# A graph network on one core: an own order for the first four steps, and dummy transposes of the identity on TensorE

## The edit

Each operation becomes a small function of its group (`do_w0(n)`, `do_xh0(n)`, ...), and each engine calls them in an order of its own for the first steps; from k = 4 to 27 a loop has the order of before, and the last steps follow it. The loads are issued in another order; the convolution's, the gates' and the message's weights have semaphores of their own. The split is done in six pieces (`do_whi0` to `do_whi5`, `do_wlo0` to `do_wlo5`) that are spread over the first steps. `w_raw` takes the place of buffers that are used later, and the message's weights have a tile `w_ms`. Ahead of and between the first groups' products TensorE gets `do_warm(n)`: n transposes of the identity into a bank that nothing reads.

```diff
         @block.sync
-                if k == -3:
-                    load(0, 0)
-                    load_first()
-                    load_constants()
-                if -3 <= k < NG - 4:
-                    load(k + 4, s % 2)
-                if k == -3:
-                    load_weights()
+            do_lda(1)
+            do_ldx(1)
+            do_lda(2)
+            do_ldfirst()
+            do_ldx(2)
+            do_ldb(1)
+            do_ldb(2)
+            do_ldconsts()
+            do_ldconv()
+            do_lda(3)
+            do_lda(4)
+            do_ldx(3)
+            do_ldgates()
...
         @block.scalar
-                if k == -1:
-                    act.wait_ge(S["w_sum_made"], 1)
-                    nc.scalar.activation(w_hi[:], w_raw[:, 0:N_SPLIT], ACT.Copy).then_inc(S["weights_hi"], 1)
+            def do_whi1():
+                act.wait_ge(S["loads_weights"], 2 * 16)
+                nc.scalar.activation(w_hi[:, W_CONV2:W_CONV2 + TAPS:2], w_raw[:, W_CONV2:W_CONV2 + TAPS:2], ACT.Copy).then_inc(S["weights_hi"], 1)
...
+            do_bb(1)
+            do_xh0(1)
+            do_h0t(1)
+            do_u0(1)
+            do_bb(2)
+            do_z1a(1)
+            do_whi0()
+            do_z1t(1)
+            do_whi1()
+            do_xh0(2)
+            do_self1(1)
+            do_whi2()
+            do_h0t(2)
+            do_spa(1)
...
         @block.tensor
+            def do_warm(n):
+                pe.wait_ge(S["ident_made"], 2)
+                for i in range(n):
+                    nc.tensor.transpose(GZ[:, i % G], ident[:], ident[:])
+
+
+            do_warm(40)
+            do_h0p(1)
+            do_w0(1)
+            do_warm(2)
+            do_a0(1)
+            do_warm(64)
+            do_z1p(1)
+            do_warm(3)
+            do_w1n(1)
+            do_w1(1)
+            do_a1(1)
+            do_h0p(2)
+            do_w0(2)
+            do_warm(4)
+            do_a0(2)
+            do_warm(44)
+            do_a2(1)
+            do_warm(5)
+            do_w2(1)
+            do_warm(6)
+            do_z1p(2)
+            do_warm(7)
+            do_w1n(2)
+            do_w1(2)
+            do_a1(2)
+            do_htp(1)
+            do_msg(1)
...
```

More of the change, by code:

```diff
@@ L280, in graph_net, with wait @@
         x_stored = (S["x_stored_0"], S["x_stored_1"])
-        def wait(eng, sem, n):
+        def wait(eng, sem, n, each=1):
             if n > 0:
[L286 to L294, removed]
+                eng.wait_ge(sem, each * min(n, NG))
         block = ctx.enter_context(nc.Block())
@@ L313, in load_constants @@
                     sp.dma_start(dst, src).then_inc(S["loads_consts"], 16)
[L314 to L329, removed]
@@ new lines, in _ @@
+            do_ldx(6)
+            do_ldx(7)
+            do_ldb(6)
+            do_st(1)
+            do_st(2)
+            do_ldb(7)
+            for k in range(4, 28):
+                do_ldx(k + 4)
+                do_lda(k + 4)
+                do_ldb(k + 4)
+                do_st(k - 1)
+            do_ldx(32)
+            do_lda(32)
+            do_ldb(32)
+            do_st(27)
+            do_st(28)
+            do_st(29)
+            do_st(30)
+            do_st(31)
+            do_st(32)
@@ new lines, in _ @@
+            do_rs2(5)
+            do_he(4)
+            do_q1(6)
+            do_crs(6)
+            do_ho(4)
+            do_rs3(5)
+            for k in range(4, 28):
+                do_rsd(k + 4)
+                do_rs0(k + 4)
+                do_x2b(k + 2)
+                do_rs2(k + 2)
+                do_q1(k + 3)
+                do_crs(k + 3)
+                do_ho(k + 1)
+                do_he(k + 1)
+                do_rs3(k + 2)
+            do_rsd(32)
+            do_rs0(32)
+            do_x2b(30)
@@ new lines, in _ @@
+            do_spa(1)
+            do_spe(1)
+            do_spl(1)
+            do_bb(3)
+            do_u0(2)
+            do_whi3()
+            do_h2(1)
+            do_xh0(3)
+            do_z2t(1)
+            do_z1a(2)
+            do_z1t(2)
+            do_whi4()
+            do_xh3(1)
+            do_self1(2)
+            do_ht(1)
+            do_hthi(1)
+            do_spa(2)
+            do_spe(2)
+            do_h0t(3)
+            do_spl(2)
+            do_c1(1)
+            do_c1hi(1)
@@ new lines, in _ @@
+            do_hil(1)
+            do_whi5()
+            do_hir(1)
+            do_u0(3)
+            do_pea(1)
+            do_peb(1)
+            do_dlt(1)
+            do_drt(1)
+            do_h2(2)
+            do_ex(1)
+            do_cshi(1)
+            do_msg(1)
+            do_z2t(2)
+            do_bb(4)
+            do_z1a(3)
+            do_xnhi(1)
+            do_z1t(3)
+            do_xh0(4)
+            do_xh3(2)
+            do_self1(3)
+            do_xchi(1)
+            do_hthi(2)
@@ new lines, in _ @@
+            do_ht(2)
+            do_spa(3)
+            do_h0t(4)
+            do_spe(3)
+            do_spl(3)
+            do_c1(2)
+            do_c1hi(2)
+            do_ger(1)
+            do_cshi(2)
+            do_gez(1)
+            do_geln(1)
+            do_u0(4)
+            do_hil(2)
+            do_rz(1)
+            do_peb(2)
+            do_hir(2)
+            do_pea(2)
+            do_h2(3)
+            do_dlt(2)
+            do_bb(5)
+            do_z2t(3)
+            do_msg(2)
@@ new lines, in _ @@
+            do_drt(2)
+            do_z1a(4)
+            do_nea(1)
+            do_neb(1)
+            do_ex(2)
+            do_z1t(4)
+            do_xh0(5)
+            do_xh3(3)
+            do_xnhi(2)
+            do_nq(1)
+            do_hthi(3)
+            do_xchi(2)
+            do_ht(3)
+            do_self1(4)
+            do_h0t(5)
+            do_c1(3)
+            do_c1hi(3)
+            do_spa(4)
+            do_spe(4)
+            do_ger(2)
+            do_spl(4)
+            do_gez(2)
@@ new lines, in _ @@
+            do_bb(6)
+            do_u0(5)
+            do_geln(2)
+            do_msg(3)
+            do_rz(2)
+            do_pea(3)
+            do_hil(3)
+            do_cshi(3)
+            do_hir(3)
+            do_peb(3)
+            do_h2(4)
+            do_dlt(3)
+            do_xh0(6)
+            do_z2t(4)
+            do_nea(2)
+            do_neb(2)
+            do_nq(2)
+            do_drt(3)
+            do_z1a(5)
+            do_ex(3)
+            do_z1t(5)
+            do_xh3(4)
@@ new lines, in _ @@
+            do_xnhi(3)
+            do_ht(4)
+            do_hthi(4)
+            do_xchi(3)
+            do_self1(5)
+            do_h0t(6)
+            do_c1(4)
+            do_c1hi(4)
+            do_spa(5)
+            do_spe(5)
+            do_spl(5)
+            do_ger(3)
+            do_gez(3)
+            do_bb(7)
+            do_u0(6)
+            do_cshi(4)
+            do_geln(3)
+            do_msg(4)
+            do_hil(4)
+            do_hir(4)
+            do_rz(3)
+            do_peb(4)
@@ new lines, in _ @@
+            do_pea(4)
+            do_h2(5)
+            do_dlt(4)
+            do_drt(4)
+            do_ex(4)
+            do_z2t(5)
+            for k in range(4, 28):
+                do_z1a(k + 2)
+                do_nea(k - 1)
+                do_neb(k - 1)
+                do_xnhi(k)
+                do_z1t(k + 2)
+                do_nq(k - 1)
+                do_xh0(k + 3)
+                do_xh3(k + 1)
+                do_ht(k + 1)
+                do_hthi(k + 1)
+                do_self1(k + 2)
+                do_xchi(k)
+                do_h0t(k + 3)
+                do_c1(k + 1)
+                do_c1hi(k + 1)
+                do_spa(k + 2)
+                do_spe(k + 2)
+                do_ger(k)
+                do_spl(k + 2)
+                do_gez(k)
+                do_bb(k + 4)
+                do_geln(k)
+                do_u0(k + 3)
+                do_rz(k)
+                do_cshi(k + 1)
+                do_hir(k + 1)
+                do_hil(k + 1)
+                do_peb(k + 1)
+                do_pea(k + 1)
+                do_h2(k + 2)
+                do_dlt(k + 1)
+                do_drt(k + 1)
+                do_msg(k + 1)
+                do_ex(k + 1)
+                do_z2t(k + 2)
@@ new lines, in _ @@
+            do_z1a(30)
+            do_nea(27)
+            do_neb(27)
+            do_xnhi(28)
+            do_z1t(30)
+            do_nq(27)
+            do_xh0(31)
+            do_xh3(29)
+            do_ht(29)
+            do_hthi(29)
+            do_self1(30)
+            do_xchi(28)
+            do_h0t(31)
+            do_c1(29)
+            do_c1hi(29)
+            do_spa(30)
+            do_spe(30)
+            do_ger(28)
+            do_spl(30)
+            do_gez(28)
+            do_bb(32)
@@ new lines, in _ @@
+            do_geln(28)
+            do_u0(31)
+            do_rz(28)
+            do_cshi(29)
+            do_hir(29)
+            do_hil(29)
+            do_peb(29)
+            do_pea(29)
+            do_h2(30)
+            do_dlt(29)
```

(618 more changed lines are left out.)

1661 lines of the change are left out of this document (1096 added, 565 removed).

## The computation

```python
h = relu(layernorm(x));  x = x + relu(D^-1/2 (adj + I) D^-1/2 (h @ W.T + b)) * mask
h = relu(layernorm(x));  x = x + softplus(xn @ W_self + (I - A_norm) @ xn @ W_neigh)    # xn = layernorm(h)
h = relu(layernorm(x));  x = x + D^-1/2 adj D^-1/2 (h @ weight) + bias
h = relu(layernorm(x));  x = x + L3(h)
# L3: conv1 (1 tap), batch norm, relu; conv2 (17 taps), batch norm, + h, relu -> x_conv
#     s = h @ w_se.T + b_se;  A = exp(-|s_i - s_j|^2);  x_nmp = A @ relu(h @ w_msg.T + b_msg)
#     GRU cell with input [x_conv, x_nmp] and state h
```

## Where the time went without the edit

| | |
|---|---|
| time, median of 3 | 942.65 us (942.31 to 943.05) |
| the profiled execution's own time | 943.33 us |
| its span | 939.8 us |
| TensorE busy | 880.6 us (94%) |
| VectorE busy | 848.5 us (90%) |
| ScalarE busy | 801.4 us (85%) |
| GpSimd busy | 351.3 us (37%) |

### One profiled run, no edit

The page is one execution under the profiler, slowest core; times in us unless marked ns, Lnnn a source line. Parts: engine busy times, 40 slices in busy tenths (PEclk is TensorE's granted clock), DMA queues, the critical chain, the costliest instruction groups (busy, mean ns, idle before and its releaser), DMA issues.

```text
span 939.8 us, 19550 instructions
## 1 busy us (share of the span) xinstructions
PE 880.6 (94%) x6368; PEld 825.1 (88%) x6368; DVE 848.5 (90%) x3282; ACT 801.4 (85%) x1794; POOL 351.3 (37%) x302
## 2 busy tenths in 40 slices
PE   2349999999999999999999999999999999999995
PEld 1348999999999999999999999999999999999984
DVE  4588999999999999999999999999999999999754
ACT  3547999999999999999998999999999999998863
POOL 3233443443434334334443444434434334342210
PEclk9959999999999999999999999999999999999997
DMA  6111111011112110211111011111110111200000
GB/s 168 34 34 35 35 47 46 16 43 45 36 46 47 46 42 17 46 35 46 46 46 46 30 29 46 35 46 46 46 47 14 44 44 37 47 12 13 12 12 23
DMA packets 120966, 37.19 MB, mean 40 GB/s; under 512 B 70048, under 2 KB 120608, under 8 KB 120736
## 3 DMA queue, kind: packets, MB, share of 16 engines
q1 hardware_dynamic: 120864, 35.94, 16.2%
HBM read 27.54 MB, written 8.39 MB: 38 GB/s over the span
## 4 chain that ended last, share of the span: by engine, by line
PE 90%; DVE 4%; ACT 3%; SPq 1%; issue 1%; DMA 1%; POOL 0%; DVEq 0%; ACTq 0%
PE bank_conv L862 12%; PE bank_conv L863 11%; PE bank_conv L864 11%; PE bank_c L855 9%; PE bank_a L855 6%; PE bank_a L849 5%; PE bank_hn L855 3%; PE bank_rb L964 3%; PE bank_in L855 3%; PE bank_rb L855 3%; PE bank_z L862 2%; PE bank_rb L863 2%; PE bank_z L864 2%; PE bank_rb L864 2%; PE bank_rb L862 2%; PE bank_z L863 2%
## 5 line engine op out<-in xcount | busy, mean ns | idle before, releaser
L862 PE MATMUL bank_conv<-c_hi,w_hi 128*128 128x264 f32 (+1 forms) x544 | 161.1, 296 | 1.2 <-DVE c_lo L661 1.2
L863 PE MATMUL bank_conv<-c_lo,w_hi 128*128 128x264 f32 (+1 forms) x544 | 156.1, 287 | 0.0
L864 PE MATMUL bank_conv<-c_hi,w_lo 128*128 128x264 f32 (+1 forms) x544 | 155.8, 286 | 0.0
L862 PEld LDWEIGHTS bank_conv<-c_hi,w_hi 128*128 128x128 f32 x544 | 102.6, 189 | 4.3 <-DVE c_lo L661 1.6
L863 PEld LDWEIGHTS bank_conv<-c_lo,w_hi 128*128 128x128 f32 x544 | 102.4, 188 | 4.2
L385 POOL TENSOR_TENSOR rsd<-pind,neg_half 128x8 f32<-128x8 f32 x32 | 52.4, 1636 | 140.1 <-DVE pind L834 140.1
L864 PEld LDWEIGHTS bank_conv<-c_hi,w_lo 128*128 128x128 f32 x544 | 102.6, 189 | 0.0
L862 PE MATMUL bank_conv<-cs_hi,w_hi 128*128 128x256 f32 x288 | 84.8, 295 | 0.0
L602 DVE BATCH_NORM_STATS2 st<-x 128x6 f32<-128x128 f32 x384 | 83.5, 281 | 1.2
L863 PE MATMUL bank_conv<-cs_lo,w_hi 128*128 128x256 f32 x288 | 82.4, 286 | 0.0
L864 PE MATMUL bank_conv<-cs_hi,w_lo 128*128 128x256 f32 x288 | 82.3, 286 | 0.0
(11 more groups left out here) (209 smaller groups left out, 3078.7 us busy)
## 6 DMA issues: line engine op xcount, KB each, us to landing
x_in<-in_x SPq DMA_DIRECT2D x32, 256.0 KB, 2.9
adj_in<-in_adj SPq DMA_DIRECT2D x32, 256.0 KB, 3.5
adj_b<-in_adj SPq DMA_DIRECT2D x128, 64.0 KB, 3.3
out<-x SPq DMA_DIRECT2D x32, 256.0 KB, 2.3
w_raw<-in_conv_t SPq DMA_DIRECT2D x1, 1088.0 KB, 5.5
w_raw<-in_ih_t SPq DMA_DIRECT2D x1, 384.0 KB, 5.2
w_raw<-in_hh_t SPq DMA_DIRECT2D x1, 192.0 KB, 4.9
b_bc<-in_rows SPq DMA_DIRECT2D x2, 64.0 KB, 3.4
```

The lines of the kernel that those rows point to most:

```text
L862: nc.tensor.matmul(dst, w_hi[:, w], hi, start=start, stop=False)
L863: nc.tensor.matmul(dst, w_hi[:, w], lo, start=False, stop=False)
L864: return nc.tensor.matmul(dst, w_lo[:, w], hi, start=False, stop=stop)
```

## On the chip

| | before | after |
|---|---|---|
| time, median of 4 | 942.72 us (942.31 to 943.05) | 926.53 us (925.08 to 927.28) |
| the profiled execution's own time | 943.33 us | 927.28 us |
| its span | 939.8 us | 925.5 us |
| TensorE busy | 880.6 us (94%) | 896.7 us (97%) |
| VectorE busy | 848.5 us (90%) | 847.8 us (92%) |

The account below looks back on a forecast made before the run. TensorE was taken to bound the long middle, with the start-up chain ahead of it; 6 (loads) + 2.5 (cast) + 2.5 (w_lo) + 5 (clock) - 1 (queueing) = 15 us less gave 927.5 us, range 919 to 935 us.

Parts of the forecast that it names:

- What the chain gains moves the end one for one: Once convolutions run, TensorE has hardly a hole, so time gained by the first convolution shortens the end almost equally.
- The loads: Start of the chain: issuing both adjacencies at the front frees VectorE, held until 14.94 us; 6 us less.
- The cast: Mid-chain on ScalarE: splitting the 3.83 us w_hi cast into six pieces, most in gaps, saves about 2.5 us.
- The weight differences: On the start-up chain, VectorE's w_lo of 2.33 us and the second piece behind it: likewise 2.5 us less.
- The clock: Start-up chain: dummies keep TensorE awake, saving 0.82 us on each of some five products, plus some transposes; 5 us.
- Queueing behind dummies: Start-up chain: new waiting behind dummies and pieces, counted as about 1 us against the gains.
- The feared case: Low-clock dummies ahead of real work: 64 take 18 us, costing 17 us with the others; 945 us; slower 0.04.
- the sum: Gains up to the first convolution, less queueing: 6 + 2.5 + 2.5 + 5 - 1 = 15 us.

## Looking back

### Why the prediction was right

The forecast was 927.5 us, in a range from 919 to 935 us; the median is 926.53 us. The main cause of the gain is the new order of the first steps, not the dummies. With the dummies left out the kernel took 930.14 us against 941.75 us before, so the order alone gives 11.6 us; the dummies give another 3.6 us on top of it (the two make 15.2 us, since the kernel before took 941.75 us beside that run and 942.72 us beside the changed kernel). The same dummies in the old order took 941.39 us, a ratio of 0.9992 with 1 in its interval.

**What the chain gains moves the end one for one: right.** From the start of the first convolution to the end of the span it is 869.4 us before, 869.2 us after, and 868.9 to 869.1 us in the five other kernels with the new order of the later first steps. Only the profiled execution of the old order with dummies differs (871.5 us). Of these 2.1 us 0.4 went to a clock still below full speed behind that start, and some 1.6 us to the last group's first convolution, at 904 us, where the clock fell once more behind a hole of 1.53 us; in the kernel before it stayed at 1.00 behind the same hole.

The head start of the first group over the kernel before, read from both traces as the difference of an operation's start:

| where | before, us | after, us | head start, us |
|---|---|---|---|
| y0, the sum ahead of the first aggregation | 18.26 | 12.72 | 5.54 |
| t0, behind that aggregation | 21.11 | 14.67 | 6.44 |
| transposes of z | 31.41 | 25.09 | 6.32 |
| first softplus | 43.73 | 33.31 | 10.42 |
| product with W2 | 55.59 | 44.46 | 11.13 |
| x3, the third layer's output | 58.47 | 46.54 | 11.93 |
| scaling of x3's layer norm | 64.39 | 51.52 | 12.87 |
| first convolution | 70.38 | 56.28 | 14.10 |

**The loads, forecast at 6 us: about right as a head start, too large as a cause.** y0 leads by 5.54 us. With the old load order and the old place of the second group's row sum alone put back, y0 came only 3.35 us later and the time was 928.7 us, 2.2 us more. Some 2 us of that lead are other work that stood ahead of y0 on VectorE in the old order: with loads, cast and dummies all undone, y0 started at 16.32 us, still 1.94 us ahead. And a wait of the same kind was left: the load of group 3's adjacency, issued behind the weights, lands at 22.6 us, and its row sum stands in VectorE's order ahead of the first group's next step, which could have started at 22.7 us and started at 23.2 us.

**The cast, forecast at 2.5 us: undersized beside the dummies.** Between the transposes of z and the softplus the lead grows by 4.1 us. The cast as one instruction again delayed the softplus by 2.8 us and the first convolution by 5.7 us, for 931.63 us. What the forecast lacked is the second effect: the delay opened a hole of 4.87 us on TensorE, behind which its products ran at half speed. Where no dummies held the clock up, loads and cast put back together cost 5.5 us, of which an estimate of 3 us is the cast's (the transposes of z came 2.42 us later for the loads), and that is near the forecast.

**The weight differences, forecast at 2.5 us: oversized, as far as the traces tell.** The two steps where these differences (w_lo) stood on the old chain, to x3 and to the scaling of x3's layer norm, gain 0.8 and 0.94 us, the first of them also through a faster product. No run tried it alone. The new pieces still cost: on GpSimd the power operation of that layer norm took 1.91 us, begun just behind a piece of w_lo, where it had taken 1.01 us.

**The clock, forecast at 5 us by five fast products: the step that was mis-sized.** The dummies gave 3.6 us, or 4.6 us if each kernel is taken against the kernel before of its own session. Three of the products that were meant (with W1 twice, and the aggregation behind them) still took 2.07, 1.91 and 1.40 us in the profiled execution (the longest of its four), at a granted clock of 0.54 from 25.1 to 32 us. The 64 dummies take 7.15 us, not the whole wait, and a hole of 3.48 us followed them. With 88 dummies that hole was 0.39 us, the granted clock 1.00, the first two products took 1.16 and 1.06 us, and the first convolution came 1.93 us earlier. The 3.6 us came from other products instead, against the kernel without dummies: the first two of group 1 (2.05 and 2.08 to 1.13 and 1.16 us), the aggregation and the product of the third layer (2.08 and 2.07 to 1.16 us each), and those of group 2 ahead of the convolution. The Trainium skill, "TensorE: Matmul & The Clock Gate", section "Why this matters for your kernels", advises against idle gaps between bursts of matmuls; the trace agrees for the holes of 3.48 and 4.87 us, behind which products took 2.07 and 2.08 us. The length of a hole does not settle it alone. With the cast in one piece the first aggregation took 2.08 us behind holes of 1.83, 0.78 and 0.36 us, and with the old loads 1.16 us behind holes of 2.16, 0.78 and 2.52 us.

**Queueing behind dummies, forecast at 1 us: not seen as such.** Even with 88 dummies the transposes of z still waited 0.39 us for ScalarE behind the last of them, and the time was not longer. The feared case, 64 dummies at 18 us, did not come: they took 7.15 us, and 8.82 us with the old loads: 0.11 to 0.14 us each, where the forecast took 0.28 us each from four.

**What the sum had left out.** Ahead of the first convolution the old order has the second group's W1 product and the aggregation behind it between the transposes of x3 and the convolution, 4.20 us (66.18 to 70.38 us); the new one puts them in front, 2.73 us (53.55 to 56.28 us). With loads, cast and dummies undone, 6.3 us of the gain were still there (935.6 against 941.9 us), where the forecast's two terms for what is left, 2.5 us for w_lo and part of the 6 us for the loads, come to less. So 15 us was near the measured 16.2 us (15.2 us against the later executions of the kernel before) by luck: terms that were too large and terms that were missing met. How the 6.3 us split over VectorE's constants, w_lo and this order is read from the traces only.

### What to carry to other kernels

Where a long full stretch of one engine follows a start-up chain, find the first instruction of that stretch and count the chain up to it; its head start was worth its full length here. Take large one-off work (weight casts, sums that wait for a later load) out of in-order queues ahead of that chain before anything else: with the rest of the new order it gave 11.6 of the 15.2 us, and only then did dummies pay anything that can be told from zero. Size dummies to the hole: a rest of 3.5 us left the next products at half speed, and a delay elsewhere cost twice its length when it opened such a hole (2.8 us at the softplus, 5.7 us at the convolution).

### What the runs showed of the hardware

- The row of the granted clock does not tell a slow TensorE in the first stretch. Between 30 and 40 us of the kernel before it reads 1.00 while the product with W1, eight matmuls, takes 2.07 us; only from 46 us on does it read 0.50, and there such products take 2.08 us. In the first stretch the durations are the better sign: 2.07 us is the lower level (1.2 GHz) against 1.16 us in the kernel with 88 dummies.
- One kernel's time scatters by what the clock does, and one such place lies far from the dummies. In the old order with dummies (938.53 to 943.29 us in ten executions) the clock of the profiled one fell in the last step, behind a hole of 1.53 us that left it at 1.00 in the kernel before, and cost 1.6 us. In the new order times spread over 0.6 us without dummies (929.80 to 930.44 us) and over 2.2 us with them (925.08 to 927.28 us), but the kernel before, without any, spread over 3.2 us in 13 executions (941.01 to 944.19 us). So that dummies widen the scatter is not shown. Behind the same 40 dummies the first aggregation took 1.16 us in one traced execution and 1.73 us in another, where the hole behind the dummies was 2.01 instead of 0.95 us.
- Two GpSimd power operations on 128 x 4 elements took 2.06 and 1.91 us where they began 0.16 and 0.17 us behind a piece of w_lo on VectorE. The same two took 1.01 us in the kernel before, and the first took 1.01 us in the kernel with the cast in one piece, where it began 0.03 us ahead of the same piece. Their readers started at once behind the longer spans. The Trainium skill, "GPSIMD Engine Reference", section "1. Specifications", says that GpSimd's access to SBUF is shared with VectorE and contends with VectorE instructions that have two inputs there; w_lo has two, and the trace agrees.
